# Attention with relative bias and a gated feed-forward: the first unit's bias chunks inside the projection stage's last batch, and three stages as one program without barriers

**Profile.** One profiled execution on the slowest core, in us unless ns is written; L12 is line 12 of the kernel. 1 busy time (PEld: TensorE's weight loads), 2 busy tenths in 40 slices (PEclk: granted clock), 3 DMA queues, 4 the chain that ended last, 5 costly groups with the idle time before them and its releaser, 6 DMA issues. The chain is left out here.

```text
span 781.7 us, 19102 instructions
## 1 busy us (share of the span) xinstructions
PE 648.1 (83%) x8066; PEld 471.8 (60%) x8066; DVE 551.1 (70%) x928; ACT 557.1 (71%) x654; POOL 273.9 (35%) x185
## 2 busy tenths in 40 slices
PE   4527743499999999999999999997779899898993
PEld 2213313367667667676676766764568688687682
DVE  3829983277777778778787777876665757768546
ACT  1445542389798798988989889887657867778663
POOL 2213341806309045090450813601062181441801
PEclk9777875589999999999999999998989999999998
DMA  3471376122314214123142231404020000000001
GB/s 72 114 268 56 100 216 188 18 62 58 101 32 95 64 52 114 55 75 83 44 114 63 66 93 35 123 29 136 14 81 2 0 1 1 1 27 2 1 27 55
DMA packets 40143, 53.53 MB, mean 68 GB/s; under 512 B 5664, under 2 KB 30528, under 8 KB 37632
## 3 DMA queue, kind: packets, MB, share of 16 engines
q1 hardware_dynamic: 40056, 52.28, 24.6%
HBM read 39.59 MB, written 11.94 MB: 66 GB/s over the span
## 5 line engine op out<-in xcount | busy, mean ns | idle before, releaser
L961 PE MATMUL p_s<-q_sb,k_sb 96*128 96x128 bf16 (+1 forms) x1600 | 171.0, 249 | 18.3 <-DVE probs L1107 14.5
L1225 ACT ACTIVATE probs<-p_s 128x1024 f32<-128x1024 f32 x160 | 156.6, 1017 | 18.2 <-DVE p_s L1116 10.6
L1225 ACT ACTIVATE probs<-probs 128x1024 f32<-128x1024 f32 x128 | 133.5, 1055 | 46.4 <-DVE probs L1107 46.2
L1005 PE MATMUL p_o<-probs,v_sb 128*32 128x128 f32 (+1 forms) x3200 | 159.8, 331 | 7.5 <-ACT o_acc L1243 4.7
L961 PEld LDWEIGHTS p_s<-q_sb,k_sb 96*128 96x128 bf16 x1600 | 113.0, 100 | 77.6 <-issue 29.4
L917 POOL TENSOR_SCALAR_AFFINE_SELECT even_b<-even_b 128x2048 f32<-128x2048 f32 x32 | 75.4, 2357 | 220.2 <-ACT even_b L1236 220.2
L1107 DVE TENSOR_TENSOR probs<-p_s,even_b 128x1024 f32<-128x1024 f32 x96 | 115.0, 1220 | 27.5 <-PE p_s L961 15.4
L1005 PEld LDWEIGHTS p_o<-probs,v_sb 128*32 128x32 f32 x3200 | 84.6, 111 | 40.7 <-issue 13.5
L1654 PE MATMUL p_z<-hid_hi,h_hi 128*128 128x512 f32 x256 | 102.0, 398 | 1.7 <-POOL hid_lo L1575 1.7
L1657 PE MATMUL p_z<-hid_lo,h_hi 128*128 128x512 f32 x256 | 101.0, 395 | 0.0
L982 PE MATMUL p_s<-q_rows,rel_w 72*128 72x64 bf16 x2048 | 84.8, 197 | 18.2 <-DVE probs L1107 8.7
(11 more groups left out here) (177 smaller groups left out, 883.7 us busy)
## 6 DMA issues: line engine op xcount, KB each, us to landing
k_sb<-k_dram SPq DMA_DIRECT2D x48, 192.0 KB
q_sb<-q_dram SPq DMA_DIRECT2D x16, 576.0 KB
q_rows<-qr_dram SPq DMA_DIRECT2D x42, 192.0 KB
q_dram<-q_parts SPq DMA_DIRECT2D x12, 256.0 KB, 6.1
k_dram<-k_parts SPq DMA_DIRECT2D x12, 256.0 KB, 6.1
qr_dram<-q_turned SPq DMA_DIRECT2D x12, 256.0 KB, 6.1
x_all<-in_L_attn_x_dram SPq DMA_DIRECT2D x4, 512.0 KB, 4.7
every<-in_L_ffn_h_w_dram SPq DMA_DIRECT2D x2, 1024.0 KB, 8.2
```

The source lines that it names most:

```text
L961: last = nc.tensor.matmul(slot[:, c:c + n * BLK], k_sb[hg][:, h * S + j * BLK:h * S + (j + 1) * BLK], ap(q_sb[hg], at, [[HG * S, KROWS], [ ...
L1005: last = nc.tensor.matmul(p_o[32 * h:32 * h + 32, at:at + blocks * BLK], v_sb[hg][:, j, h * 32:(h + 1) * 32], probs[n % PBUFS][:, h, col * ...
L1225: nc.scalar.activation(to, got, ACT.Exp, scale=SCALE).then_inc(t_exp, 1)
```

**Starting point.**

| | before |
|---|---|
| time, median of 3 | 781.52 us (781.38 to 782.22) |
| the profiled execution | 783.46 us, span 781.7 us |
| PE busy | 648.1 us (83%) |
| DVE busy | 551.1 us (70%) |
| ACT busy | 557.1 us (71%) |
| POOL busy | 273.9 us (35%) |

**Task.**

```python
q = split_heads(x @ Wq + bq)          # x here is layernorm(x)
k = split_heads(x @ Wk + bk)
v = split_heads(x @ Wv + bv)
scores = einsum('bhid,bhjd->bhij', q, k)
rel = einsum('bhid,pd->bhip', q, rel_key)
rel_idx = clip(j - i + p - 1, 0, p - 1)
bias = take_along_axis(rel, rel_idx, axis=3)
logits = where(j <= i, (scores + bias) * scale, -inf)
out = softmax(logits) @ v
x = x + layernorm(out @ Wo + bo)

h = silu((y @ w1.T) * s1) * ((y @ w2.T) * s2)     # y = layernorm(x)
h = gelu((h @ h1.T) * sh1)
h = gelu((h @ h2.T) * sh2)
x = x + layernorm((h @ w3.T) * s3)
```

**Patch.** Stage one, the branch, attention and the feed-forward part become functions that run one after the other on each engine within a single block. Buffers of stage one that overlap later ones are laid out anew, and what the barriers had guarded is guarded by waits: probs buffers 2 and 3 wait for the last stores (room_free), the feed-forward part waits for the last exps and output transposes. even_b gets its place ahead of stage one's buffers. The loads of the first unit's q_rows, q_sb and k_sb (both halves) are issued at batch 2 in place of batch 3 (where only the first half of q_sb and k_sb was loaded). In the last batch TensorE computes four even chunks after q and k have left PSUM, two after the score bound and two after the flags' sums, through two PSUM slots; ScalarE copies all eight. GpSimd makes the first unit's masks in the last batch, and VectorE takes over that batch's three turned copies. The bound's parts go from three to two, written straight from PSUM without m_neg. The loop over the middle batches is unrolled.

The diff, changes of indentation aside, cut to its core:

```diff
+MPARTS = 2
+FIRST_BEFORE = 4
...
-    def batches(eng, body):
-        body(0, True, False)
-        with eng.Fori(1, B - 1) as b:
-            body(b, False, False)
-        body(B - 1, False, True)
+    def batches(body):
+        for b in range(B):
+            body(b, b == 0, b == B - 1)
...
-    with nc.Block() as block:
-        @block.sync
-        def _(sp):
+    def sync_one(sp):
...
             def shift(b):
-                sp.wait_ge(s_mr, b * 2 + 2)
+            sp.wait_ge(s_mr, b + 1)
...
             def batch(b, first, last):
-                if last:
-                    sp.wait_ge(s_qst, 16 * PARTS * b)
-                    sp.wait_ge(s_kst, 16 * PARTS * b)
-                    sp.wait_ge(s_mst, 16 * (b - 1))
-                    sp.wait_ge(s_rst, 16 * PARTS * b)
+            if b == 2:
+                sp.wait_ge(s_mst, 16)
                     sp.dma_start(q_rows[:, :], ...).then_inc(t_qr[0], 16)
-                    load_k(0, 0)
-                    load_q(0, 0)
+                for hg in range(2):
+                    load_k(0, hg)
+                    load_q(0, hg)
                 if not first:
                     shift(b - 1)
                 for part, made in enumerate((s_hi, s_mid, s_low)):
                     sp.wait_ge(made, b * 2 + 2)
+                store(b, q_dram, (HD * DROW, DROW), part, q_parts, s_qst)
+                store(b, k_dram, (DROW, PARTS * DROW), part, k_parts, s_kst)
+                if not last:
+                    turned(b, part)
             shift(B - 1)
+        for part in range(PARTS):
+            turned(B - 1, part)
             sp.wait_ge(s_mst, 16 * B)
+        sp.wait_ge(s_gap, B + 3)
...
+    def gpsimd_one(pool):
-            for b in range(B):
+        for b in range(B - 1):
+            (turned copies of batch b)
+            if b == 1:
+                pool.wait_ge(s_vst, 1)
+                for hg in range(2):
+                    widen(pool, 0, hg)
+        for m in range(MASKS):
+            masks(pool, 0, m)
+        pool.wait_ge(s_gap, B + 3)
...
+    def vector_one(dve):
             def shift_rest(b):
-                dve.wait_ge(s_mhi, b * 2 + 1)
-                nc.vector.tensor_tensor(m_rest[:, :], m_neg[:, :], m_parts[:, 0, :], ALU.subtract).then_inc(s_mr, 1)
+            dve.wait_ge(s_mneg, b * 2 + 2)
+            nc.vector.scalar_tensor_tensor(out=m_parts[:, 1, :], in0=p_tr[0:H, :], scalar=-1.0, in1=m_parts[:, 0, :],
+                                           op0=ALU.mult, op1=ALU.subtract).then_inc(s_mr, 1)
...
+        gap(B - 1)
...
+        shift_rest(B - 1)
+        low_q(B - 1)
             dve.wait_ge(s_gsum, 1)
             nc.vector.tensor_reduce(out=flags[:, :], ...).then_inc(s_gap, 1)
+        low_k(B - 1)
+        dve.wait_ge(s_rst, 16 * PARTS * (B - 1))
+        for part in range(PARTS):
+            if part == 2:
+                dve.wait_ge(s_low, B * 2 - 1)
+            nc.vector.tensor_copy(turned_view(q_turned, part), untouched_view(q_parts, part)).then_inc(s_turned, 1)
+        dve.wait_ge(s_gap, B + 3)
+        dve.wait_ge(s_low, B * 2)
...
+    def scalar_one(act):
+            act.wait_ge(s_qf, b + 1)
+            nc.scalar.activation(q_pos[:, :], qf[:, :], ACT.Relu).then_inc(s_pos, 1)
+            if last_batch:
+                for c in range(FIRST_BEFORE):
+                    copy_act(act, "even", c)
                 (q_parts and k_parts, hi and mid)
+            if not first:
+                act.wait_ge(s_mst, b * 16)
                 for j in range(2):
                     act.wait_ge(s_u, b * 2 + j + 1)
+                nc.scalar.activation(m_parts[:, 0, j * 512:(j + 1) * 512], p_tr[0:H, j * 512:(j + 1) * 512],
                                          ACT.Identity, scale=-1.0).then_inc(s_mneg, 1)
+            if last_batch:
+                for c in range(FIRST_BEFORE, FILL):
+                    copy_act(act, "even", c)
...
+    def tensor_one(pe):
+            else:
+                pe.wait_ge(s_rw, 32)
+                pe.wait_ge(s_qf, B)
+                pe.wait_ge(s_kf, B)
+                for c in range(FIRST_BEFORE):
+                    relative(pe, "even", c)
                 bound(b)
...
+        for c in range(FIRST_BEFORE, FIRST_BEFORE + 2):
+            relative(pe, "even", c)
             pe.wait_ge(s_mneg, B * 2)
+        pe.wait_ge(s_mr, B)
             pe.wait_ge(s_gap, B + 2)
             pe.wait_ge(s_wany, 2)
             (two matmuls for the flags' sums)
+        for c in range(FIRST_BEFORE + 2, FILL):
+            relative(pe, "even", c)
+        pe.wait_ge(s_gap, B + 3)
+        pe.wait_ge(s_vst, B)
...
+    def room_free(eng, m):
+        if m >= 2:
+            eng.wait_ge(s_turned, PARTS * B)
+            eng.wait_ge(s_qst, 16 * PARTS * B)
+            eng.wait_ge(s_kst, 16 * PARTS * B)
+        if m == 3:
+            eng.wait_ge(s_mst, 16 * B)
...
+    def masks(pool, u, m):
+        r = m * MCH * RCH
+        filled(pool, ("even", u * FILL + (m + 1) * MCH - 1))
+        blocks = [[EVENB * BLK, 128], [2 * BLK, QB], [1, MCH * RCH]]
+        far, near = (ap(even_b, kind[0] * BLK + r, blocks) for kind in (FAR, NEAR))
+        nc.gpsimd.affine_select(out=far, in_=near, ...).then_inc(t_far, 1)
+        wait_alone(pool, t_far, u * MASKS + m + 1, t_alone)
+        nc.gpsimd.affine_select(out=near, in_=near, ...).then_inc(t_near, 1)
...
+        sync_one(sp); sync_far(sp); sync_two(sp); sync_three(sp)
...
+            gpsimd_one(pool); gpsimd_far(pool); gpsimd_two(pool); gpsimd_three(pool)
...
+            tensor_one(pe); tensor_far(pe); tensor_two(pe); tensor_three(pe)
...
+            vector_one(dve); vector_far(dve); vector_two(dve); vector_three(dve)
...
+            scalar_one(act); scalar_two(act); scalar_three(act)
...
+        sp.wait_ge(ffn.t_s, NU * STEPS)
...
+        pool.wait_ge(ffn.t_otr, 2 * NU)
...
+        pe.wait_ge(ffn.t_exp, NU * STEPS)
+        pe.wait_ge(ffn.t_o, 2 * NU)
```

More of the change, by code:

```diff
@@ L201, in build @@
     v_sb = [sb(f"v_sb{p}", [128, NB, HG * 32], F32, operands) for p in range(2)]
+    even = ExitStack()
+    even_b = sb("even_b", [128, EVENB * BLK], F32, even)
+    even.close()
     one = ExitStack()
     wq_sb, wk_sb, wv_sb = (sb(n, [128, 128], F32, one) for n in ("wq_sb", "wk_sb", "wv_sb"))
[L207 to L208 removed]
     rel_n = sb("rel_n", [128, P // 128, HD], F32, one)
@@ L728, in build @@
     even.close()
-    even_b = sb("even_b", [128, EVENB * BLK], F32, two)
+    sb("even_room2", [128, EVENB * BLK], F32, two)
     odd_b = sb("odd_b", [128, UH * ODDW * BLK], F32, two)
@@ new lines, in widen, with relative @@
+    def widen(pool, u, hg):
+        if u > 0:
+            pool.wait_ge(t_pv, u * SETS - (1 - hg) * (NG - EVEN))
+        at = (u * 2 + hg) * (NB * 32)
+        nc.gpsimd.tensor_copy(v_sb[hg][:, :, :].rearrange("p n (h d) -> p n h d", h=HG)[:, :, :, 0:HD],
+                              vo_all[:, at:at + NB * 32].rearrange("p (n h d) -> p n h d", n=NB, h=HG)).then_inc(t_v, 1)
+    def relative(pe, kind, c):
+        entry = (kind, c)
+        u = c // FILL
+        if kind == "even" and c % (FILL // 2) == 0:
+            half = (c % FILL) // (FILL // 2)
+            if u == 0 or half == 0:
+                pe.wait_ge(t_qr[0], 16 + u * (PARTS * 16))
+            else:
+                pe.wait_ge(t_qr[1], u * (PARTS * 16))
+        freed(pe, entry)
+        slot = p_s[SLOT_OF[entry]]
+        q = q_rows[:, :].rearrange("k (h r i) -> k r h i", h=UH, i=NB)
+        for x in range(RCH):
+            r = (c % FILL) * RCH + x
+            w0 = BLK - 1 - r if kind == "odd" else P - 1 - r
+            last = nc.tensor.matmul(slot[:, x * QB:(x + 1) * QB], rel_w[0:ROWS, w0:w0 + BLK], q[:, r, :, :],
+                                    start=True, stop=True)
+        last.then_inc(t_rel, 1)
@@ new lines, in gpsimd_two @@
+    def gpsimd_two(pool):
+        for u in range(1, NU):
+            for m in range(MASKS):
+                masks(pool, u, m)
+            for hg in range(2):
+                widen(pool, u, hg)
+        pool.wait_ge(t_rel, REL["odd", NU * FILL - 1])
+        pool.wait_ge(t_o, B)
+        nc.gpsimd.tensor_copy(ffn.y[:, :, :].rearrange("p n (g d) -> p n g d", g=BG),
+                              vo_all[:, 0:NB * 128].rearrange("p (g n d) -> p n g d", g=BG, n=NB)).then_inc(ffn.r_oc, 1)
+        pool.wait_ge(ffn.r_dv, 7)
+        pool.wait_ge(ffn.r_x, 16)
+        nc.gpsimd.tensor_tensor(ffn.x1_first[:, :, :], ffn.x1_first[:, :, :], ffn.y[:, :, :], ALU.add).then_inc(ffn.r_x1, 1)
@@ L882, in build @@
+    ptwo.close()
+    two.close()
+    operands.close()
+    sync_three, gpsimd_three, tensor_three, scalar_three, vector_three = \
+        stage3(nc, sb, ps, sem, ident, vo_all, x, out, WEIGHTS, ffn, flags, wo_sb, bo_b, s1_c, s2_c, sh1_c, sh2_c, s3_c)
     with nc.Block() as block:
@@ L1012, in outputs @@
-            def outputs(u, hg):
-                pe.wait_ge(t_acc, u * 2 + hg + 1)
-                for n in range(NB):
```

(161 more changed lines are left out.)

2052 lines of the change are left out of this document (999 added, 1053 removed).

**Predicted.** The bound was a serial chain of chunks and masks at the start of attention. 26 us from an earlier first add plus 1.5 us for the second barrier, less 1 us, gave 26.5 us saved: 755 us, range 748 to 765.

**Effect.** New time over old: 0.9746, so faster.

The time after is 761.12 us, median of 4 runs (759.65 to 763.1), against 781.45 us for the kernel before, the median of its 4 runs in the same series. The ratio is 0.9746 (95% interval 0.9715 to 0.9776): 20.3 us less, against 26.5 us forecast. The profiled execution of the kernel after is the longest of its four (763.1 us) and has a span of 761.4 us.

What follows compares the result with a forecast made beforehand.

Steps and rivals of the forecast that it cites:

- 1 us given back: Subtracted from the 27.5 us sum: 1 us for turned copies moving to VectorE and stores freeing probs buffers three and four late.
- First term: Start of attention: chunks moved behind the last batch's kf, ready at 99.5 us, let the first mask start near 104 us.
- the ways to a slower kernel: Larger load delays batch 2's stores, masks and VectorE slow each other, first adds stall past 155 us: 785 us (slower 0.03).
- Second term: GpSimd's mask passes take 19.6 us, ending near 124 us; plus 3 us for waits and VectorE: first add near 127 us.
- the sign of it: VectorE beside GpSimd in stage one's last batch: k_rest took 2.97 us instead of its usual 1.21 beside a GpSimd copy.
- Third term: Second barrier, before the feed-forward part: held TensorE for 4.38 us, of which removing it was counted to save 1.5 us.

**Why the prediction was right on direction and range, and counted 6 us too much.**

The prediction said 755 us, 26.5 us less than before, from an earlier first add of a bias (26 us, out of an early first mask and the time of the masks), the border before the feed-forward part (1.5 us) and 1 us given back. Measured were 761.1 us, 20.3 less.

The main cause, as forecast: the first unit's masks no longer hold up attention as long. Before, GpSimd's eight mask passes ran from 133.58 to 153.20 us while VectorE sat idle for 12 us, and the first add of a bias came at 153.23 us. After, the first mask starts at 106.50 us and the first add is at 134.59 us, 18.6 us earlier, nine tenths of the gain. It takes both halves of the change, early chunks and no borders, to get all of that. With the chunks back behind the flags but no borders the kernel took 770.99 us (783.94 before in that series) and its first add was at 143.76 us; with chunks and masks early but all borders back it took 770.71 us (781.48 before) and its first add was at 140.97 us, since the first scores could only start at 137.21 us. With one half put back 11 to 13 us of gain are left, with neither 20. These parts overlap and are not the price of each half alone: both kernels keep the shorter end of stage one (its flags at 119.78 us with the chunks late and 119.49 with the borders back, 125.91 before), which no run put back.

First term, the first mask near 104 us: it started at 106.50. The step took the end of kf, the copy of k out of PSUM behind which the chunks stand, at 99.5 us from the kernel before and did not ask what the moved loads do to the store queued behind them. That store of 64 KB, of batch 1's score bound, was issued at 81.61 us behind 3.5 MB of loads and landed 18.4 us later; ScalarE waited 9.52 us for it ahead of kf, which ended at 103.1, 3.6 us later than in the kernel before. The way from there to the first mask was 1.1 us shorter than assumed. With the store issued ahead of the loads kf started at 95.98 us and not 102.04, and the first mask at 100.06. The prediction named the larger early load only among the ways to a slower kernel, and as a delay of another batch's stores.

Second term, the masks in 19.6 us plus 3 us for waits and contention: they took 28.1 us, so the 3 us should have been 8.5. This is the step that was most off. One of its two reasons cost nothing: the last two chunks, held until the flags' sums, were copied by 123.0 us, while GpSimd was still in its fifth pass until 127.1. The other cost all of the 8.5 us. The prediction saw the sign of it, k_rest (k less its first part, two inputs from SBUF) at 2.97 us beside a GpSimd copy and 1.21 without, but did not add up how much work of that kind VectorE had beside the masks. The sum, made after the fact: the instructions of VectorE that read two tensors from SBUF, or copy or scale one within it, between 106.5 and 124.9 us, last by themselves 1.0 (the remainder of own), 1.3 (q_rest), 1.2 (k_rest alone), 0.2 (low_max), 1.2, 1.2 (low parts) and 2.9 us (three turned copies): 9.0 us. With 19.6 us of masks that is 28.6, against 28.1 measured. One pass of 2.36 us lasted 8.23 while VectorE ran its low parts and turned copies. With the turned copies moved to ScalarE all eight passes took 24.4 us; the same sum gives 25.7 there (19.6 + 6.1), 1.3 too much, so it is an upper estimate.

The Trainium skill, page SBUF — State Buffer, section "Who interferes with whom", says that a VectorE instruction in a 2-port mode or with two SBUF inputs and a GpSimd instruction that reads SBUF exclude each other for a whole instruction. The trace agrees: k_rest took 3.36 us beside a mask pass, a scaling of 128x3 elements (low_max) 2.32 us, while a reduce from PSUM beside another pass kept its 1.22 us. Not every scaling waited: one of 128x1 elements (gap_any) kept its 0.15 us beside a pass.

So the move of the turned copies from GpSimd to VectorE, in the prediction part of "1 us back", was no relief for the masks: from the first mask to the first add it is 28.1 us with the copies on VectorE and 24.5 with them on ScalarE. With both losses mended (copies on ScalarE, store ahead of the loads) the first add came at 128.95 us and the kernel took 756.8 us, near the 127 us and 755 us forecast. There ScalarE had a new wait of 8.1 us for the stores of batch 2, behind the same loads, and GpSimd sat idle for 6.55 us between its fourth and fifth pass, until ScalarE had copied the next two chunks.

Third term, 1.5 us for the border before the feed-forward part: right for what it priced, too low for the whole. TensorE's first matmul there comes 2.56 us after the start of VectorE's last weight split in the kernel before and 1.06 us after it in the kernel after, 1.5 us sooner. From that split to the end the kernel before took 213.4 us and the kernel after 210.2. With that border alone put back it took 213.0. Three kernels with the border lie at 211.8 to 213.4 us, five without at 209.9 to 211.1, so the groups are about 2.4 us apart. What is over the 1.5 us goes with TensorE's granted clock right behind the start: from 5 to 15 us after the split it was 0.82 in the kernel before, 0.96 in the kernel after and 0.83 with the border alone put back. Whether the border causes that isn't shown.

The 1 us given back came out near in size (1.6 us more between first add and last weight split) by chance: the third and fourth probs buffers, which were to wait for stores, waited for nothing in the trace, and the time between two such marks varies by itself. A unit of attention lasts 49.3 us, and 50.7 us where TensorE's granted clock dips. Windows of 50 us that begin 50 us after the first add, of the kernel before and then of the kernel after, show it (in the columns PE, PEld, DVE, ACT and POOL busy time, then granted clock, DMA share and GB/s):

```profile
203.20:253.20 50.00, 47.36 (x869) 34.94 (x869) 37.98 (x39) 42.50 (x45) 19.07 (x9) 0.97 0.28 71
```

```profile
184.60:234.60 50.00, 47.20 (x884) 34.62 (x876) 39.32 (x41) 43.82 (x46) 19.86 (x11) 1.00 0.29 77
```

At a mean of 0.97 in the kernel before VectorE got 39 instructions done in 50 us, at 1.00, which is 2.4 GHz throughout, in the kernel after 41. The kernel before had two such long units in its profile, the kernel after one, and a second dip in its last stretch, from the last unit's start to the last weight split. There the clock was at 0.50, which is 1.2 GHz, from 489.8 to 491.8 us; in the first 6 us of the stretch TensorE had been busy for 4.55, at 1.00. That stretch took 69.5 us in this profile and 67.6 to 67.8 us in the kernel before and the six others. The kernel after also had a slower run-in: the first 12 us from its first add were at a clock of 0.61 against 0.69. These two cost 1.75 and 0.9 us, the long unit less won 1.4 us. Why the clock dips in some units and not in others stays open; single microseconds between two profiles should not be read as an effect of a change here.

So the sum went: first add 18.6 in place of 26 us, the end behind the last weight split 3.2 in place of 1.5, given back 1.6 in place of 1; 20.3 in all. The direction and the path were right, the time of masks beside VectorE's work was not. That the forecast missed by 6 us and not by 8 is owed to the end, which gave 1.7 us more than it was priced at, and not to the reasoning.

**What to carry to other kernels.**

When work of GpSimd is moved beside work of VectorE, add the durations of those VectorE instructions that read two SBUF tensors or copy or scale within SBUF to GpSimd's own time, as an upper estimate: here 19.6 + 9.0 us against 28.1 measured, and 19.6 + 6.1 against 24.4 with the copies on ScalarE. Before a load is issued early, list what is queued behind it and who waits for that: a 64 KB store took 18.4 us to land, and moving it ahead of the loads won 6 us at the copy of k out of PSUM and 3.3 at the first add, as the loads then delayed other stores. Early work and the removal of a border should be costed together: with borders the first scores started at 137.21 us, though the masks had ended at 131.15, and the gains of 11 and 13 us of the two kernels with one half put back don't add up to the 20 of the whole.

**What the runs showed that was not expected.**

Which of the two engines comes first where they exclude each other differs between runs of the same code. In the kernel after VectorE ran its low parts and three copies almost without a gap (119.32 to 124.86 us) while a mask pass waited, 8.23 us in all. With only a later border added the same pass took 3.89 us, and with the delayed store issued ahead of the loads the three copies took 9.33 us in place of 2.94. The recorded starts don't tell who wins: the pass recorded from 118.85 us did not hold up VectorE's low part recorded from 119.32, which kept its 1.20 us. The first add moves little by the order (134.59 and 133.84 us), as it needs both engines' work: it followed the last mask in the one run and VectorE's own last copies in the other.

Kernels that differ only in stage one or at a border showed 413.3 to 416.7 us between first add and last weight split, a spread of 3.4 us that no edit explains and that goes at least in part with the granted clock: the kernels had between none and two units of 50.7 us or more, and one had the last stretch of 69.5 us.
